# Bias vectors loaded to one partition ahead of the weights, norm vectors in a small broadcast, bias matmuls moved forward

### What does this kernel compute?

```python
x = x + xattn(layernorm(x), ctx, ctx, mask, Wq, bq, Wk, bk, Wv, bv, Wo, bo, q_norm_w, k_norm_w)

def xattn(query, key, value, attention_mask, ...):   # query 512x128, key 77x128, 16 heads of 8
    q = heads(query @ Wq.T + bq)
    k = heads(key @ Wk.T + bk)
    v = heads(value @ Wv.T + bv)
    q, k = rmsnorm(q, q_norm_w), rmsnorm(k, k_norm_w)
    attn = softmax(where(mask, -inf, q @ k.T * SCALE))
    return (attn @ v) @ Wo.T + bo
x = x + ffn(layernorm(x), w_gate, w_up, w_down)
x = x + dtw_align(ctx, layernorm(x))
x = x + moe(layernorm(x), gate_w, w1, w2, w3)
```

### What does the change do?

The row of 400 numbers is split. bq and bk go to partition 0 alone, as the first transfer of ScalarE's queue, with a semaphore of their own. bo and the norm vectors are broadcast to all partitions by the sync queue, behind the small mask transfer, with another semaphore, for which VectorE alone waits. On TensorE the three bias matmuls (queries of both halves, keys) come first and wait for the biases only; the key projection then waits for context and weights. The stir at the start has 6 matmuls in place of 12. On ScalarE the square of the keys comes ahead of the second half's standard deviation.

```diff
--- before.py
+++ after.py
@@ -235,8 +235,8 @@
         PS = ctx.enter_context(nc.psum_tensor("PS", [P, 8, 512], F32))
 
         ld_x = [sem(f"ld_x{h}") for h in range(2)]
-        ld_attn, ld_small, ld_ctx, ld_mk, ld_mask, ld_ffn, ld_w13, ld_w2, ld_rows = map(sem, (
-            "ld_attn", "ld_small", "ld_ctx", "ld_mk", "ld_mask", "ld_ffn", "ld_w13", "ld_w2", "ld_rows"))
+        ld_attn, ld_bias, ld_norm, ld_ctx, ld_mk, ld_mask, ld_ffn, ld_w13, ld_w2, ld_rows = map(sem, (
+            "ld_attn", "ld_bias", "ld_norm", "ld_ctx", "ld_mk", "ld_mask", "ld_ffn", "ld_w13", "ld_w2", "ld_rows"))
         c_ident, c_idle, c_step, c_heads, c_ones, c_path, c_walk, c_route, v_step, p_step = map(sem, (
             "c_ident", "c_idle", "c_step", "c_heads", "c_ones", "c_path", "c_walk", "c_route", "v_step", "p_step"))
         (xn_ok, xT_ps, xT_sb, q_ps, qsq_ok, qn_ok, qhi_ok, q3_ok, q3_ps, q3_sb, k_ps, ksq_ok, kn_ok, khi_ok, k3_ok, k3_ps,
@@ -297,8 +297,8 @@
             sp.dma_start(X[:, 0:half, :].rearrange("p q d -> p (q d)"), x[:, 0:HX]).then_inc(ld_x[0], 16)
             sp.dma_start(CX[:, :], ctx_in).then_inc(ld_ctx, 16)
             sp.dma_start(X[:, half:Q, :].rearrange("p q d -> p (q d)"), x[:, HX:2 * HX]).then_inc(ld_x[1], 16)
-            sp.dma_start(SM[:, :], small.partition_broadcast(P)).then_inc(ld_small, 16)
             sp.dma_start(mk[:, :], mask.rearrange("a k -> k a")).then_inc(ld_mk, 16)
+            sp.dma_start(SM[:, 2 * D:], small[:, 2 * D:].partition_broadcast(P)).then_inc(ld_norm, 16)
             sp.dma_start(mi[:, :], mask.partition_broadcast(P)).then_inc(ld_mask, 16)
             sp.dma_start(wi[:, :], ffn).then_inc(ld_ffn, 16)
 
@@ -476,6 +476,7 @@
 
         @block.scalar
         def _(act):
+            act.dma_start(SM[0:1, 0:2 * D], small[:, 0:2 * D]).then_inc(ld_bias, 16)
             act.dma_start(AW[:, :], attn).then_inc(ld_attn, 16)
 
             def copy(out, in_):
@@ -507,9 +508,9 @@
 
 
             std_of_rows(0)
-            std_of_rows(1)
             act.wait_ge(k_ps, 1)
             nc.scalar.activation(KSQ[:, :], PS[0:KL, 4, 0:D], ACT.Square).then_inc(ksq_ok, 1)
+            std_of_rows(1)
             rows_out(0)
             act.wait_ge(kss_ok, 1)
             root_of_squares(kss[:, :], epsq[0:KL, :]).then_inc(kst_ok, 1)
@@ -702,7 +703,7 @@
             first_stats(1)
             first_rows(1)
 
-            dve.wait_ge(ld_small, 16)
+            dve.wait_ge(ld_norm, 16)
             step.link(V.tensor_scalar(qkw[:, :], kwb, SCALE, None, ALU.mult))
             step.link(V.tensor_tensor(qkw[:, :], qkw[:, :], qwb, ALU.mult))
             dve.wait_ge(ksq_ok, 1)
@@ -1052,7 +1053,7 @@
 
 
             pe.wait_ge(c_idle, 1)
-            stir(7, 12)
+            stir(7, 6)
             pe.wait_ge(c_ident, 1)
             pe.wait_ge(c_ones, 2)
             one = ones_f[0:1, :]
@@ -1063,9 +1064,11 @@
                     ins = nc.tensor.transpose(PS[:, h, q * P:(q + 1) * P], XN[:, h * half + q, :], ident[:, :])
                 ins.then_inc(xT_ps, 1)
 
-            def project(h):
+            def biases(h):
                 mm(PS[:, 2 + h, 0:HC].rearrange("p (q d) -> p q d", q=half), one, bc(BQ[0:1, :].unsqueeze(1), [1, half, D]),
                    stop=False, skip_group_check=True)
+
+            def project(h):
                 pe.wait_ge(xT_sb, h + 1)
                 for q in range(half):
                     t = h * half + q
@@ -1081,10 +1084,12 @@
                                               Q3[:, t, g, :].bitcast(F32), ident[:, :])
                 ins.then_inc(q3_ps, 1)
 
+            pe.wait_ge(ld_bias, 16)
+            biases(0)
+            biases(1)
+            mm(PS[0:KL, 4, 0:D], one[:, 0:KL], BK[0:1, :], stop=False)
             pe.wait_ge(ld_ctx, 16)
             pe.wait_ge(ld_attn, 16)
-            pe.wait_ge(ld_small, 16)
-            mm(PS[0:KL, 4, 0:D], one[:, 0:KL], BK[0:1, :], stop=False)
             mm(PS[0:KL, 4, 0:D], CT3[:, 0:KL], WK, start=False).then_inc(k_ps, 1)
             stir(7, 2)
             rows_T(0)
```

### What did one profiled run look like?

How to read it: one execution, slowest core, us unless ns; L and a number is a source line. 1 busy time by engine, 2 the same in 40 slices (tenths; PEclk the granted TensorE clock), 3 DMA queues, 4 the chain that set the end, 5 groups by cost and what they waited for, 6 DMA issues and landing times.

```text
span 190.0 us, 2934 instructions; the slowest of 8 cores (186.1 to 190.0 us)
## 1 busy us (share of the span) xinstructions
PE 118.4 (62%) x938; PEld 92.3 (49%) x938; DVE 119.2 (63%) x460; ACT 72.4 (38%) x172; POOL 75.7 (40%) x167
## 2 busy tenths in 40 slices
PE   6489987887986788232233256545113336799993
PEld 2045774776975547222232245444011113399993
DVE  1424387522248447999999999984774444486553
ACT  3112353245361647676667766663000000122220
POOL 7820000996013514765566566659970000100000
PEclk9955599999999999755555555555555555769999
DMA  5989950000000000420000000000000000000000
GB/s 160 70 232 237 292 213 3 2 0 0 3 2 0 0 5 22 121 49 0 0 0 0 2 3 0 0 2 3 2 0 0 0 0 0 0 0 3 0 3 28
DMA packets 2556, 6.92 MB, mean 36 GB/s; under 512 B 511, under 2 KB 1772, under 8 KB 2284
## 3 DMA queue, kind: packets, MB, share of 16 engines
q1 hardware_dynamic: 2396, 6.47, 13.8%
q10 hardware_dynamic: 144, 0.26, 0.5%
HBM read 5.52 MB, written 1.21 MB: 35 GB/s over the span
## 4 chain that ended last, share of the span: by engine, by line
PE 38%; DVE 37%; issue 12%; ACT 5%; DMA 4%; SPq 1%; POOL 1%; POOLq 0%; DVEq 0%; ACTq 0%
PE PS L1045 35%; DVE PT L884 9%; DVE hit L942 8%; DVE MM L900 5%; DMA SM<-in_small_dram 4%; DVE WS L915 3%; DVE WS L905 2%; ACT QT L482 1%; DVE top L780 1%; PE PS L1145 1%; DVE bst L680 1%; DVE VX L729 1%; DVE XN L687 1%; ACT PT L611 1%; ACT KB L536 0%
## 5 line engine op out<-in xcount | busy, mean ns | idle before, releaser
L1045 PE MATMUL PS<-ident,PT 32*64 32x20 f32 x216 | 16.4, 268 | 23.0 <-DVE PT L884 23.0
L1045 PEld LDWEIGHTS PS<-ident,PT 32*64 32x64 f32 x216 | 14.5, 209 | 24.6 <-DVE WS L905 24.4
L1045 PE MATMUL PS<-idle 128*128 128x512 bf16 x59 | 23.2, 502 | 3.7 <-POOL idle L338 1.5
L942 DVE SCALAR_TENSOR_TENSOR hit<-JH,PS,FT 128x16 f32<-128x16 f32 x39 | 15.1, 387 | 11.9 <-PE PS L1045 11.9
L884 DVE TENSOR_TENSOR_SCAN PT<-SQ,PT,QN 64x64 f32<-64x64 f32 x52 | 21.9, 423 | 0.6 <-ACT SQ L634 0.5
L1045 PE MATMUL PS<-hs,blk 128*128 128x1 f16 x39 | 7.3, 187 | 19.2 <-DVE hit L942 19.2
L458 POOL TENSOR_TENSOR QN<-WS 64x128 f32<-64x128 f32 x27 | 10.6, 392 | 19.7 <-DVE WS L905 19.7
L905 DVE TENSOR_TENSOR_SCAN WS<-MM,WS,DP 64x64 f32<-64x64 f32 x44 | 16.7, 379 | 1.5
L412 POOL TENSOR_SCALAR std<-mv 128x2 f32<-128x2 f32 x5 | 1.2, 231 | 37.9 <-DVE mv L683 37.9
L482 ACT ACTIVATE XNT<-PS 128x256 f32<-128x256 f32 x5 | 1.9, 380 | 36.4 <-PE PS L1393 34.0
L629 ACT ACTIVATE QN<-QN,tiny 64x128 f32<-64x128 f32 x27 | 10.9, 403 | 11.5 <-POOL QN L458 11.5
(11 more groups left out here) (252 smaller groups left out, 313.8 us busy)
## 6 DMA issues: line engine op xcount, KB each, us to landing
MW<-in_moe_dram SPq DMA_DIRECT2D x1, 2048.0 KB, 14.0
MW<-in_moe_dram SPq DMA_DIRECT2D x1, 1028.0 KB, 15.2
cost_skewed<-bigs SPq DMA_DIRECT2D x2, 448.0 KB, 4.9
wi<-in_ffn_dram SPq DMA_DIRECT2D x1, 576.0 KB, 9.3
DP<-cost_skewed SPq DMA_DIRECT2D x1, 416.0 KB, 4.7
AW<-in_attn_dram ACTq DMA_DIRECT2D x1, 258.0 KB, 3.0
X<-in_x_dram SPq DMA_DIRECT2D x2, 128.0 KB, 3.5
CX<-in_ctx_dram SPq DMA_DIRECT2D x1, 243.5 KB, 3.6
```

Source lines behind the costliest of these rows:

```text
L942: V.scalar_tensor_tensor(hit[:, :, :], JH[:, :, :], came, bc(FT[:, i // RW:i // RW + NB, i % RW, i // RW].unsqueeze(2), [P, NB, 2]), ALU.i ...
L1045: return nc.tensor.matmul(o, l, r, start=start, stop=stop, **kw)
```

### What were the times without the change?

| what | value |
|---|---|
| measured time, median of 3 runs | 192.37 us (191.91 to 192.45) |
| span of the profiled execution, slowest core (core 5) | 190.0 us |
| spans of the cores in that execution | 186.1 to 190.0 us |
| busy in the span: TensorE, VectorE, ScalarE, GpSimd | 62%, 63%, 38%, 40% |
| chain that ended last: TensorE, VectorE, DMA | 38%, 37%, 4% |
| DMA in the span | 6.92 MB |

### Did it help?

The edit saved 3.7% of the run time.

The kernel after takes 185.09 us (184.88 to 185.56, 4 runs), against 192.41 us (191.91 to 193.69) for the kernel before on the same chip: ratio 0.9628, interval 0.9586 to 0.967, some 7.2 us faster.

A forecast was written before the change was run, and what follows sets the result against it. The prediction took the early chain to run through the broadcast row landing at 10.06 us, with TensorE idle 3.54 us. Keeping 4.5 to 5 of 5.9 us, plus 0.5 for the clock, gave 192.4 - 5.2 = 187.2 us, range 184.0 to 190.2.

The forecast's parts named there:

- the pause goes and the key projection starts about 3.7 us earlier: TensorE's start: zeros matmuls end near 4.1 us, biases near 7.2, so the key path starts about 3.7 us earlier.
- that start, and 1.1 us per half for the moved biases, make 5.9 us, of which 4.5 to 5 stay: At the transposes of the keys: 5.9 us gained, some lost to VectorE's norm wait or key work, 4.5 to 5 kept.
- the clock gives 0.5 us: Slow cores' clock after the start: full clock may come earlier without a pause; 0.5 us of gain, with a wide margin.
- the norm broadcast may hold VectorE up: VectorE before the key transposes: waiting for the norm broadcast, still behind large inputs, takes back some of the 5.9 us.
- the way to the other side: TensorE's start: one-row biases keep the clock low, norm broadcast still lands near 10 us; 193 us, slower given chance 0.04.
- later stages pass the gain on: After the start: later stages wait for it only through the rows, so the gain of 5.2 us should reach the end.

### Why was the prediction right, and where its sizes were off?

The forecast was a gain of 5.2 us, to 187.2 us with a range of 184.0 to 190.2. Measured were 185.09 us (before: 192.41 us) and a gain of some 7.2 us. The direction and the place were right, the sizes of the terms were not: the earlier start was counted too high and the clock far too low. The two errors run against each other, and it is in part luck that the time still falls into the range.

**Main cause.** The largest part of the gain, 3.2 to 3.6 of 7.2 us, is TensorE's clock. In the kernel before, TensorE stood still for 3.5 to 4.9 us until the 400-wide broadcast landed near 10 us, and behind that pause the one-row matmuls of the query biases lay between the transposes and the projections. On five of eight cores everything then ran at the low clock until 20 to 24 us: from the key projection to ScalarE's first copy of the row maxima took 20.0 us there, and 15.2 us on every core once the pause was filled with zeros matmuls, with the start as late and the biases where they were. That alone took the kernel from 191.92 to 187.58 us. Moving the biases out of that stretch does it too: with a late start and the pause kept, the kernel took 187.1 us with the query biases ahead of the pause and 191.86 us with them back behind it. The change does both, and the clock's gain is got once, not twice. Nor is it got in full: after the change that time is 16.6 to 18.9 us, and on two cores the low clock came back behind waits of 1.4 and 1.2 us, or 1.5 and 0.6, and lasted to about 18 us.

**The sum by runs, in shares of 192.4 us.** The norm broadcast split, the key bias moved and the context waited for as late as before, with the query biases in place: 0.4 us, within the noise. Query biases moved ahead of the pause: 4.6 us, of which about 1.0 is what they cost without a long pause (with all three biases back in place, 12 zeros matmuls and waits of at most 1.4 us ahead of them, the kernel took 186.11 us, 1.0 over the kernel after, with overlapping intervals) and the other 3.6 the clock. The cores' timelines give 3.2 for it, the difference between slow and fast cores of the kernel with the biases back behind the pause. Early key projection in place of the wait for the broadcast: 2.2 us, the hold-up of the second half by ScalarE's new order included. Together 7.2 us. By the intervals, and as runs on several chips enter this sum, each term is good to no better than about 1 us.

**Step: the pause goes and the key projection starts about 3.7 us earlier.** Right: it started at 6.99 us on the slowest core after, against 10.81 us before, and at 5.7 to 7.3 us over the cores (before: 10.4 to 11.3).

**Step: that start, and 1.1 us per half for the moved biases, make 5.9 us, of which 4.5 to 5 stay.** Too large. These were durations read at the low clock. The start gave 2.2 us. The traces suggest two reasons, neither tested alone: work begun early still runs at the low clock on six cores, or falls back to it behind short waits, and the second half of the rows comes no earlier. Its normalised tiles were ready at 8.9 to 11.2 us over the cores after, against 7.9 to 10.1 before. On the slowest core VectorE's two normalisations took 2.02 us, against 0.68 on core 5 before; most of that time GpSimd was filling a tile for 1.64 us. The moved biases gave about 1.0 us, not 2.2. Together 3.2 us.

**Step: the clock gives 0.5 us.** This is the term that was mis-sized: it gave 3.2 to 3.6 us. The trace of the kernel before already had the price. Of two cores whose real work began within half a microsecond, one was at granted clock 0.50 through 20 us and one at 1.00 from 15 us on, and their spans differed by 3.9 us. As the metric is the slowest of eight cores and five were slow, the remedy was worth nearly the whole difference, not a share of it.

**Step: the norm broadcast may hold VectorE up.** It does. It landed at 11.23 us on the slowest core and was the first link of its chain. With the sum of the key squares moved ahead of that wait the kernel took 185.28 us, no less; what the wait itself costs was not measured.

**Step: the way to the other side.** One-row biases were feared to keep the clock low at the start. In part they did: behind 6 zeros matmuls and the biases six of eight cores were still at the low clock at the key projection (0.68 to 0.71 us) and reached the high one between about 10 and 17 us, while with 12 zeros matmuls there and the biases in their old places all eight had it by 6.5 to 8.4 us (0.44 to 0.48). The other two had it at the bias matmuls and lost it later, behind waits for other engines. This cost less than what the biases did in their old place, behind a pause, so the time did not go to 193 us. That the small broadcast lands near 10 us as before came true as well.

**Step: later stages pass the gain on.** Right: behind the first copy of the row maxima each core needed 158 to 160 us before and after.

The Trainium skill, in "TensorE: Matmul & The Clock Gate", Part 1, says that a pause for a DMA puts the array back to 1.2 GHz, so that the next work starts cold. The trace of the kernel before agrees, with granted 0.50 behind the pause; on core 2 the twelve zeros matmuls ended at 5.55 us, partly at the high clock, and the key bias behind the pause took 0.68 us, where 0.41 is the time at the high clock. The pause alone does not set the loss, though: the kernel with the pause and the late start but with the biases moved took 187.1 us. The low clock follows the pause, and what is issued behind it bears on how long it lasts.

Open is what it is about the bias matmuls that holds the clock low, their single row, their length or the place that they take between transposes and projections. That the clock also came later with them at the very start, away from transposes, speaks for the matmuls themselves, but fewer zeros matmuls came with it. Nor was the longer pause that came with putting them back tried without them, though cores that paused for 3.1 to 4.7 us with the biases behind the pause lost as much, and one that paused for 5.2 us with the biases ahead did not. The new place of ScalarE's square of the keys, ahead of the second half's standard deviation, was not tried alone either. Bias matmuls of 128 rows in the same place were not tried. Nor is it shown why three cores escape in the same kernel.

### What carries over to other kernels?

Price a pause of TensorE by what it does to the matmuls behind it, not by its length: compare a core on which the clock came back early with one on which it did not, and with a metric of the slowest core count nearly the whole difference. Keep one-row bias matmuls out of a stretch that follows a wait; issued while TensorE would wait anyway they cost less, though here the clock rose later behind them than behind zeros matmuls, and that needs their operands in a small transfer of their own. Zeros matmuls bridge a wait only if they last at the high clock too, at which there must be twice as many.

### What was not expected of the hardware?

- **The granted clock in the rows is not always the clock of the matmuls.** With the query biases back behind the pause, core 5 shows 1.00 from 10 to 30 us, while its four projections took 1.22 us at 18.74, where 0.71 is the time at the high clock. The Trainium skill, in "TensorE: Matmul & The Clock Gate", Part 1, "Seeing it yourself", warns that the clock's recorded events can be unreliable. The durations of one repeated matmul decide.
- **The low clock behind the pause was short or long, seldom between.** The stretch from the key projection to the first copy of the row maxima was 20.0 us on 5, 5 and 6 cores of three kernels with the biases behind a pause, and 16.6 to 16.9 on all their other cores, with nothing in between. Of the kernel with 20 zeros matmuls, the four cores with a pause were at 16.5, 16.7, 19.5 and 19.9.
- **A broadcast's landing hardly follows its size here.** 72 KB landed at 11.23 us on the slowest core, 8.48 us after its issue; 200 KB had landed at 10.06 us, 7.86 after its issue. VectorE's first read of it began at 9.6 to 11.3 us over the cores after, at 10.6 to 11.6 with 200 KB in the same place, and at 10.2 to 11.4 with 72 KB and the bias matmuls back in their old places.
- **A third clock level at the end.** In the kernel with the sum of the key squares moved, cores 0 and 1 were at granted 0.81 from 170 to 180 us, with 40 matmuls from 170 to 175 us, where the other six had 45 or 46 at 1.00. The Trainium skill, in the same section, describes a peak-current limit at 13/16 of the clock, which is 0.81, for a whole die; here cores 2 and 3 of the same die stayed at 1.00. That this limit is what acted is not shown.
